# Two PE transposes of a graph-and-experts kernel turned by DVE in 32x32 blocks that DMAs carry to their partitions

## The chip, the cores and the metric

The kernel runs on one core of a Trainium2 chip. The metric is device microseconds (us) of one execution; a program on one core has no other core to wait for. Engines are named as in the profile: PE (matrix), PEld (its weight loads), DVE (vector), ACT (scalar), POOL (GpSimd), SP (the queue that issues most DMAs). Of the kernel before, three runs were timed; one further execution was taken with the hardware profiler, and every duration below comes from it.

## What is computed

`x` holds 128 batches of 128 nodes with 256 features, in fp32. The reference, cut to what matters:

```python
def gnn(h):                     # h = layernorm(x)
    msg_in   = (einsum('mn,bnd->bmd', origin * adj, h) + edge_bias)       * sigmoid(h @ gate_weight + bias_gate)
    msg_out  = (einsum('mn,bnd->bmd', origin.T * adj, h) + out_edge_bias) * sigmoid(h @ out_gate_weight + out_bias_gate)
    msg_loop = h * sigmoid(h @ loop_gate)
    return relu(msg_in + msg_out + msg_loop)

x1 = x + gnn(layernorm(x))
x2 = layernorm(x1)
w  = softmax(mean(x2, axis=0) @ Wr + br)               # one weight per node and expert, 8 experts
h1 = relu(bn(x2 @ W1[e] + b1[e]));  h2 = relu(bn(h1 @ W2[e] + b2[e]))
y  = x1 + sum_e w[:, e] * (h2 @ Wo[e] + bo[e])
```

The three messages of a batch are one product with a 128x128 **mixing matrix** (the gated in- and out-matrices and the gated identity, added up), on top of gated biases.

## The kernel before

**Stages.** The batches go in 32 groups of four. A first part, about two thirds of the time, walks the groups in *slots*: slot s makes x1 and x2 of group s (the graph part) while the two hidden layers of all eight experts run on group s-1. A second part reads the stored hidden activations back, weights them, and applies `Wo`; nothing of it is edited.

**Units.** A slot has eight units, u = 0 to 7, one for each expert. In unit u PE does `layer1` of expert u, then `layer2` of the expert two units earlier (in units 0 and 1, of experts 6 and 7 of the slot before). Each layer is 12 matmuls of 512 columns: high and low parts of the weights with the high part of the input (L977, L979), and the high weights with the low input (L984). Slots -1, 0, 1 and the last three are written out; the rest is a loop of two slots a turn.

**Order.** Each engine's order is written by hand: a function `slot(s, par)` per engine says what it does in which unit. Engines meet only at semaphores, and each runs strictly in its order. So an instruction that waits holds up all behind it on its engine or queue. In a unit:

- ACT applies batch norm and relu to the two halves of layer 1 and of layer 2 (L495).
- DVE splits layer 1's output into high and low parts (`split1`: L799, then L801). The split of unit u writes buffers that `layer2` of unit u-2 reads, so it waits for that layer, which PE does last in unit u.
- SP stores layer 2's output (`spill`, L315); ACT may not refill that buffer, two units later, before the store has landed.

Beside that, once a slot: layer norm 1 of the next group (ACT L528), its gate logits (DVE L743), sigmoid and mixing matrix (ACT L548 and L558, DVE L753 and L761); for the slot's own group the biases that seed two PSUM banks (`seed_in`, ACT L570; `seed_out`, DVE L768), the **mixing matrix transposed** by PE (L961, four 128x128 transposes into PSUM bank 6, copied out by ACT, L578), the **messages** (PE L969, on top of the seeds), x1 (DVE L775), layer norm 2 (`norm2`, ACT L539), and **x2 transposed** by PE (L951, eight 128x128 transposes into banks 6 and 7). From there ACT and DVE take the high and low parts `xh` (L519) and `xl` (L791), which `layer1` of the next slot reads.

What the places of these are in the slot, before:

| unit | what stands there |
|---|---|
| 0 | ACT seed_in; DVE split1, then seed_out; PE layer1, transposes of the mixing matrix, layer2 |
| 2 | PE layer1, messages, layer2; DVE x1 |
| 2 to 5 | gate logits of the next group |
| 4 | ACT norm2 |
| 6 | PE transposes of x2; ACT xh; DVE xl, then the mixing matrix of the next group |

The messages' code, whose waits matter here:

```python
def messages(s, par):
    pe.wait_ge(s_mixT, s + 1)
    pe.wait_ge(s_seed2, s + 1)
    for q in range(Q):
        ins = nc.tensor.matmul(out_ps[:, q], mixT[:, q * P:(q + 1) * P], h_ring[:, par, q, :], ...)
```

Of the kernel before, what the change touches and what calls it, by code (L numbers as in the profile page):

```python
# [11 lines left out]
P = 128  # L12
# [4 lines left out]
def adj_ffn_kernel(  # L17
# [42 lines left out]
    N_CONST, N_LATE = 9, 13  # L60
    N_WARM = 24
    assert N == P and D == W1.shape[2] == 2 * P and R == 512 and NQ == 32 and E == 8

# [3 lines left out]
    with ExitStack() as ctx:  # L67
# [54 lines left out]
        with ExitStack() as side_a:  # L122
            def sba(name, shape, dt=F32):
                return side_a.enter_context(nc.sbuf_tensor(name, shape, dt))

            x_ring = sba("x_ring", [P, 2, Q, D])
            h_ring = sba("h_ring", [P, 2, Q, D])
            x2_buf = sba("x2_buf", [P, Q, D])
            mix = sba("mix", [P, Q * P])
            mixT = sba("mixT", [P, Q * P])  # L130
            in_mat = sba("in_mat", [P, P])
            out_mat = sba("out_mat", [P, P])
            edge = sba("edge", [P, 2, D])
# [16 lines left out]
            xl = [sba("xl0", [P, HW], F32R), xl1]  # L150

        w_bcast = sb("w_bcast", [P, E, N])
# [38 lines left out]
        s_mix3 = sem("loop_gate_added")  # L191
        s_mixT_ps = sem("mixing_matrix_transposed")
        s_mixT = sem("mixing_matrix_ready")
        s_seed1 = sem("in_edge_bias_gated")
# [5 lines left out]
        s_acc = sem("x2_summed")  # L200
        s_xT = sem("x2_transposed")
        s_xh = sem("x2T_hi_ready")
# [74 lines left out]
        def w_cols(e):  # L277
# [10 lines left out]
                (1, 2): (11,), (1, 3): (12,), (1, 4): (13,), (1, 5): (14,), (1, 6): (15,)}  # L288
        GATES = {2: (0, 2), 3: (3, 5), 4: (6, 8), 5: (9, 11)}
        for u in range(E):  # L290
# [8 lines left out]
        def _(sp):  # L299
# [18 lines left out]
            def store_x1(s, par):  # L318
# [3 lines left out]
                             x_ring[:, par].rearrange("p q d -> p (q d)")).then_inc(s_x1st, 16)  # L322

            def load_z2(n, slot):
                sp.dma_start(z2d[:, slot, :],
                             z2_dram[bass.ds(n, 1), :, :].rearrange("a p c -> p (a c)")).then_inc(s_zd[slot], 16)
# [25 lines left out]
            def slot(s, par):  # L352
                u0 = (s - 1) * E
                for u in range(E):
                    if some(u0 + u - 2):
                        spill(u0 + u - 2, u % 2)
                    if u == 3 and some(s, NQ):
                        store_x1(s, par)
                    if u == 6 and some(s, NQ) and some(s + 2, NQ):

                        sp.wait_ge(s_x1st, s * 16 + 16)
                        sp.wait_ge(s_x2, s + 1)
                        load_x(s + 2, par)
                    for m in weights_due(W_LOAD, s, u):
                        load_w(m)
                    if u == 4 and at(s, NQ):

                        sp.wait_ge(s_x1st, NQ * 16)
                        sp.wait_ge(s_acc, NQ + 1)
                        sp.wait_ge(s_xT, NQ * KC)  # L370
                        sp.wait_ge(s_zst[0], NQ * 16)
# [98 lines left out]
        def _(act):  # L470
# [35 lines left out]
            def relu2(v, e):  # L506

                for c in range(KC):
# [3 lines left out]
                    relu(z2[:, e % 2, c * R:(c + 1) * R], 2 + c, 1, e, c).then_inc(s_z2, 1)  # L512

            def x_hi(t, par, c):

                act.wait_ge(s_xT, t * KC + c + 1)
                if some(t - 2):
                    act.wait_ge(s_l1, (t - 1) * (E * KC))
                nc.scalar.activation(xh[par][:, c * R:(c + 1) * R], bank[:, 7 - c, :], ACT.Copy).then_inc(s_xh, 1)  # L519

# [11 lines left out]
            def norm2(s, par):  # L532

                act.wait_ge(s_rs[1], s + 1)
                if some(s - 1):
                    act.wait_ge(s_acc, s + 1)
                    act.wait_ge(s_xT, s * KC)
                for q in range(Q):
# [11 lines left out]
            def mix_in(s, par):  # L550

                act.wait_ge(s_gate, s + 1)
                if some(s - 1):
                    act.wait_ge(s_mixT_ps, s)
                else:
# [16 lines left out]

            def copy_mixT(s):

                act.wait_ge(s_mixT_ps, s + 1)
                if some(s - 1):
                    act.wait_ge(s_msg, s)
                nc.scalar.activation(mixT[:], bank[:, 6, :], ACT.Copy).then_inc(s_mixT, 1)  # L578
# [8 lines left out]
            def slot(s, par):  # L587
                u0 = (s - 1) * E
                for u in range(E):
# [4 lines left out]
                    if some(u0 + u):  # L594
                        relu1(u0 + u, u)
                    if u == 0 and some(s, NQ):
                        copy_mixT(s)
# [11 lines left out]
                    if some(u0 + u - 2):  # L609
                        relu2(u0 + u - 2, (u - 2) % E)  # L610
                    if u in (2, 3) and some(s + 1, NQ):
                        norm1(s + 1, 1 - par, u - 2)
                    if u == 4 and some(s, NQ):
                        norm2(s, par)
                    if u == 6 and some(s + 1, NQ):
                        sigmoid(s + 1, 1 - par)
# [59 lines left out]
        def _(dve):  # L676
# [79 lines left out]
            def mix_loop(s, par):  # L756
# [5 lines left out]
                ins.then_inc(s_mix3, 1)  # L762

            def seed_out(s, par):

# [14 lines left out]
            def sum_x2(s):  # L780
# [4 lines left out]
                                        ALU.add).then_inc(s_acc, 1)  # L785

            def x_lo(t, par, c):

                dve.wait_ge(s_xh, t * KC + c + 1)
                cols = slice(c * R, (c + 1) * R)  # L790
                nc.vector.tensor_tensor(xl[par][:, cols], bank[:, 7 - c, :], xh[par][:, cols].bitcast(F32),  # L791
                                        ALU.subtract).then_inc(s_xl, 1)
# [11 lines left out]
            def slot(s, par):  # L804
                u0 = (s - 1) * E
                for u in range(E):
                    if u == 1 and some(s + 1, NQ):
                        stats_done(0, s + 1)
                    if u == 3 and some(s, NQ):
# [5 lines left out]
                    if u == 3 and some(s, NQ):  # L815
                        mean_var(1, mv2[:, par])
                    if u == 0 and some(s, NQ):
                        seed_out(s, par)
                    if u == 0 and some(s + 1, NQ):
                        dve.wait_ge(s_x[1 - par], half_count(s + 1, 1 - par))  # L820
                        stats(0, x_ring[:, 1 - par], s + 1)
                    if u == 2 and some(s, NQ):
                        make_x1(s, par)
                        dve.wait_ge(s_x1, s + 1)
                        stats(1, x_ring[:, par], s)
                    if u in GATES and some(s + 1, NQ):
# [5 lines left out]
                    if u == 6 and some(s, NQ):  # L832
                        x_lo(s, par, 0)
                        x_lo(s, par, 1)
# [4 lines left out]
                    if u == 6 and some(s + 1, NQ):  # L839
                        mix_out(s + 1, 1 - par)  # L840
                        mix_loop(s + 1, 1 - par)
                    if at(s, NQ):
                        softmax(u)
# [23 lines left out]
            def softmax(u):  # L867
# [6 lines left out]
                if u == 3:  # L874
# [6 lines left out]
                    dve.wait_ge(s_x1st, NQ * 16)  # L881
                    dve.wait_ge(s_xT, NQ * KC)
                    nc.vector.tensor_tensor(w_diag[:], ident[:, None, :].to_broadcast([P, E, N]),
# [40 lines left out]
        def _(pe):  # L924
# [20 lines left out]

            def x_transposes(t, c):

                if c == 0:
                    pe.wait_ge(s_x2, t + 1)
                for q in range(Q):  # L950
# [3 lines left out]

            def mix_transposes(s):

                pe.wait_ge(s_mix3, s + 1)
                if some(s - 1):
                    pe.wait_ge(s_xl, s * KC)
                for q in range(Q):  # L960
# [89 lines left out]
            def slot(s, par):  # L1050
                u0 = (s - 1) * E
                for u in range(E):
                    if some(u0 + u):
                        layer1(s - 1, 1 - par, u, u0 + u)
                    if u == 0 and some(s, NQ):
                        mix_transposes(s)
                    if u == 2 and some(s, NQ):
# [3 lines left out]
                    if u == 6 and some(s, NQ):  # L1061
                        if at(s, 0):
                            pe.wait_ge(s_setup, 4)
                        x_transposes(s, 0)
                        x_transposes(s, 1)
                    if at(s, NQ):
# [76 lines left out]
```

## Time and profile before

| | |
|---|---|
| median of three runs | 2264.69 us (2263.77 to 2265.12) |
| the profiled execution's own time | 2264.49 us |
| its span, from the first to the last instruction | 2262.7 us |
| busy: PE, DVE, ACT, POOL | 99%, 72%, 62%, 6% of the span |
| granted PE clock, mean | 0.993 |
| DMA engines, mean busy share in a stretch of the first part | 29% |

The profile gives busy time by engine and by line, the chain of waits that ended last, the timeline of each engine in any stretch, and what each DMA queue issued. A PE matmul's record is longer than the time until the next one starts, since matmuls overlap; what PE pays for a piece of work is read from the distance between starts.

### The profile page before, as it was taken

The numbers are of one execution on the slowest core, as the hardware profiler recorded it, in microseconds if no ns is written. First come the engines' busy times: TensorE is split into PE (matmuls) and PEld (weight loads), VectorE is DVE, ScalarE is ACT, GpSimd is POOL, SyncE is SP. The second block draws the span as 40 slices with busy tenths as digits, with TensorE's granted clock in tenths as the row PEclk, the third lists the DMA queues.
The fourth block names the chain that finished last, engine by engine and source line by source line (L and its number), as shares of the span: only waits on it lengthen the run. The fifth ranks groups of instructions, "written<-read, shape, count | busy, mean of one in ns | idle before, by whom it ended". The sixth has DMA issues, their size and how long they took to land.

```text
span 2262.7 us, 34647 instructions
## 1 busy us (share of the span) xinstructions
PE 2231.3 (99%) x10974; PEld 1885.9 (83%) x10974; DVE 1631.4 (72%) x2891; ACT 1413.5 (62%) x2047; POOL 126.4 (6%) x268
## 2 busy tenths in 40 slices
PE   5999999999999999999999999999999999999999
PEld 4888888888888888888888888878888888888888
DVE  7766666666666666666666666647888888889887
ACT  4777666776676766777677766665545454545454
POOL 2100001000010000100010000000000000000000
PEclk7999999999999999999999999999999999999999
DMA  3323223232232322232232322246777777777775
GB/s 117 123 115 116 111 102 121 111 121 103 110 121 103 120 111 105 118 118 114 102 121 111 115 108 112 109 168 204 228 240 232 236 230 238 232 236 237 237 236 176
DMA packets 125361, 343.09 MB, mean 152 GB/s; under 512 B 11498, under 2 KB 51602, under 8 KB 125330
## 3 DMA queue, kind: packets, MB, share of 16 engines
q1 hardware_dynamic: 123762, 341.78, 42.9%
q10 hardware_dynamic: 1568, 0.92, 0.2%
q8 instruction: 17, 0.28, 0.1%
q14 instruction: 14, 0.11, 0.0%
HBM read 174.88 MB, written 167.77 MB: 151 GB/s over the span
## 4 chain that ended last, share of the span: by engine, by line
PE 97%; DVE 0%; ACT 0%; issue 0%; DVEq 0%
PE bank L1097 21%; PE bank L977 20%; PE bank L979 20%; PE bank L984 20%; PE bank L1105 11%; PE bank L969 2%; PE bank L951 1%; PE bank L961 1%; DVE h1l L801 0%; DVE h1h L799 0%; ACT x_buf L539 0%; DVE w_parts L710 0%; PE bank L1014 0%; PE bank L1033 0%; ACT h2h L585 0%
## 5 line engine op out<-in xcount | busy, mean ns | idle before, releaser
L495 ACT ACTIVATE z<-bank,bn_shift,bn_scale 128x512 f32<-128x512 f32 x1024 | 785.6, 777 | 458.8 <-PE bank L984 455.8
L799 DVE CAST h1h<-z 128x1024 fp32r<-128x1024 f32 x256 | 177.4, 693 | 511.8 <-PE bank L984 509.1
L1097 PE MATMUL bank<-w_parts,h2h 128*128 128x512 f32 x2048 | 512.8, 392 | 0.0
L585 ACT ACTIVATE h2h<-z2d 128x1024 fp32r<-128x1024 f32 x256 | 271.1, 1059 | 299.8 <-PE bank L1105 251.4
L1097 PEld LDWEIGHTS bank<-w_parts,h2h 128*128 128x128 f32 x2048 | 368.4, 189 | 65.9
L977 PE MATMUL bank<-h1h,w_parts 128*128 128x512 f32 x1024 | 411.0, 401 | 0.4 <-ACT z L495 0.4
L977 PE MATMUL bank<-xh,w_parts 128*128 128x512 f32 x1024 | 399.6, 390 | 0.7 <-ACT xh L519 0.7
L979 PE MATMUL bank<-h1h,w_parts 128*128 128x512 f32 x1024 | 399.4, 390 | 0.0
L979 PE MATMUL bank<-xh,w_parts 128*128 128x512 f32 x1024 | 399.1, 390 | 0.0
L864 DVE TENSOR_TENSOR h2l<-z2d,h2h 128x1024 fp32r<-128x1024 f32 x256 | 313.0, 1223 | 82.3 <-ACT h2h L585 82.1
L801 DVE TENSOR_TENSOR h1l<-z,h1h 128x1024 fp32r<-128x1024 f32 x256 | 313.9, 1226 | 8.7
L984 PE MATMUL bank<-xl,w_parts 128*128 128x512 f32 x1024 | 316.0, 390 | 0.0
L984 PE MATMUL bank<-h1l,w_parts 128*128 128x512 f32 x1024 | 315.3, 389 | 0.0
L856 DVE TENSOR_TENSOR z2d<-z2d,w_bcast 128x1024 f32<-128x1024 f32 x256 | 311.7, 1218 | 4.7 <-DMA z2d<-z_scratch 4.2
L1105 PEld LDWEIGHTS bank<-w_parts,h2l 128*128 128x128 f32 x2048 | 279.4, 190 | 19.9
L1105 PE MATMUL bank<-w_parts,h2l 128*128 128x256 f32 x2048 | 285.6, 282 | 0.0
L977 PEld LDWEIGHTS bank<-xh,w_parts 128*128 128x128 f32 x1024 | 192.8, 188 | 41.0 <-ACT xh L519 1.1
L984 PEld LDWEIGHTS bank<-h1l,w_parts 128*128 128x128 f32 x1024 | 192.2, 188 | 41.1
L979 PEld LDWEIGHTS bank<-xh,w_parts 128*128 128x128 f32 x1024 | 192.8, 188 | 39.9
L984 PEld LDWEIGHTS bank<-xl,w_parts 128*128 128x128 f32 x1024 | 192.5, 188 | 40.0
L977 PEld LDWEIGHTS bank<-h1h,w_parts 128*128 128x128 f32 x1024 | 192.4, 188 | 39.0 <-issue 1.4
L979 PEld LDWEIGHTS bank<-h1h,w_parts 128*128 128x128 f32 x1024 | 192.6, 188 | 37.8
(93 smaller groups left out, 1393.2 us busy)
## 6 DMA issues: line engine op xcount, KB each, us to landing
z_scratch<-z SPq DMA_DIRECT2D x256, 512.0 KB, 2.6
z2d<-z_scratch SPq DMA_DIRECT2D x256, 512.0 KB, 4.1
x_ring<-in_x_dram SPq DMA_DIRECT2D x32, 512.0 KB, 4.2
x_scratch<-x_ring SPq DMA_DIRECT2D x32, 512.0 KB, 3.4
x_in<-x_scratch SPq DMA_DIRECT2D x32, 512.0 KB, 4.8
out_dram<-x_out SPq DMA_DIRECT2D x31, 512.0 KB, 4.8
w_raw<-in_L_ffn_W_dram SPq DMA_DIRECT2D x16, 256.0 KB, 2.9
w_raw<-in_L_ffn_Wo_dram SPq DMA_DIRECT2D x8, 256.0 KB, 3.5
```

The source lines that it names most:

```text
L495: return nc.scalar.activation(z, bank[:, b, :], ACT.Relu, bias=bn_shift[:, layer, i:i + 1], scale=bn_scale[:, layer, i:i + 1])
L585: nc.scalar.activation(h2h[:, e % 2, :], z2d[:, e % ZRING, :], ACT.Copy).then_inc(s_h2h, 1)
L799: nc.vector.tensor_copy(h1h[:, par], z1[:, par]).then_inc(s_h1h, 1)
L801: nc.vector.tensor_tensor(h1l[:, par], z1[:, par], h1h[:, par].bitcast(F32), ALU.subtract).then_inc(s_h1l, 1)
L856: nc.vector.tensor_tensor(z, z, w_bcast[:, e:e + 1, :].to_broadcast([P, KC * Q, N]), ALU.mult).then_inc(s_zw, 1)
L864: nc.vector.tensor_tensor(h2l[:, e % 2, :], z2d[:, e % ZRING, :], h2h[:, e % 2, :].bitcast(F32), ALU.subtract).then_inc(s_h2l, 1)
L969: ins = nc.tensor.matmul(out_ps[:, q], mixT[:, q * P:(q + 1) * P], h_ring[:, par, q, :], start=False, stop=True, skip_group_check=True)
L977: nc.tensor.matmul(dst, w_at(w_hi, n, e, c, h), hi[:, rows], start=(c == 0), stop=False)
L979: nc.tensor.matmul(dst, w_at(w_lo, n, e, c, h), hi[:, rows], start=False, stop=False)
L984: ins = nc.tensor.matmul(dst, w_at(w_hi, n, e, c, h), lo[:, rows], start=False, stop=(c == KC - 1))
L1097: nc.tensor.matmul(bank[:, first + q, :].rearrange("p (k d) -> p k d", d=D), h2h[:, e % 2, cols], w_parts[:, :, 2, o:o + D], start=False, ...
L1105: ins = nc.tensor.matmul(bank[:, first + q, 0:D], h2l[:, e % 2, cols], w_hi[:, 2, o:o + D], start=False, stop=(e == E - 1 and c == KC - 1) ...
```

## The change

x2 and the mixing matrix are no longer turned by PE, except for the first group's. DVE turns each 32x32 block in place among its partitions (`turn_blocks`, `turn_mix`: one instruction each, into `x2_blocks` and `mix_blocks`), and 16 DMAs each, issued by SP, carry block row i and block column j to partitions 32j to 32j+31 of `x2T` and `mixT` (`move_blocks`, `move_mix`). A DMA of x2 moves 32 partitions x 8 pieces of 32 fp32, one of the mixing matrix 32 x 4 such pieces. `xh` and `xl` are then taken from `x2T` in SBUF, and ACT's copy of the transposed mixing matrix out of PSUM is gone. The waits follow: the messages wait for the move (`s_md`) in place of ACT's copy.

The order is changed with it. The messages go from unit 2 to unit 1, x1 with them, and `norm2` from unit 4 to 3; gate logits end in unit 4, sigmoid and mixing matrix stand in unit 5. The x2 turn stands in unit 4 on DVE and its move in unit 4 on SP; the mix move in unit 6 on SP, ahead of the load of a later group; `xh` and `xl` in unit 7. `seed_out` stays where it was, behind `split1` of unit 0.

```diff
+            def move_blocks(s):
+                if some(s - 2):
+                    sp.wait_ge(s_xl, s * KC)
+                sp.wait_ge(s_xb, s)
+                for i in range(NB):
+                    for j in range(NB):
+                        src = x2_blocks[i * BLK:(i + 1) * BLK, :].rearrange("p (k d) -> p k d", d=P)
+                        dst = x2T[j * BLK:(j + 1) * BLK, :].rearrange("p (k n) -> p k n", n=P)
+                        sp.dma_start(dst[:, :, i * BLK:(i + 1) * BLK],
+                                     src[:, :, j * BLK:(j + 1) * BLK]).then_inc(s_xd, 16)
+            def move_mix(s):
+                sp.wait_ge(s_msg, s)
+                sp.wait_ge(s_mt, s)
...
# SP, slot
-                    if u == 3 and some(s, NQ):
+                    if u == 2 and some(s, NQ):
                         store_x1(s, par)
+                    if u == 4 and some(s - 1) and some(s, NQ):
+                        move_blocks(s)
+                    if u == 6 and some(s) and some(s + 1, NQ):
+                        move_mix(s + 1)
...
# ACT, slot
-                    if u == 6 and some(s, NQ):
+                    if u == 7 and some(s - 1) and some(s, NQ):
                         x_hi(s, par, 0)
                         x_hi(s, par, 1)
+                    if u == 2 and some(s + 1, NQ):
+                        norm1(s + 1, 1 - par, 0)
+                    if u == 3 and some(s, NQ):
+                        norm2(s, par)
...
-                    if u == 6 and some(s + 1, NQ):
+                    if u == (6 if at(s, 0) else 5) and some(s + 1, NQ):
                         sigmoid(s + 1, 1 - par)
                         mix_in(s + 1, 1 - par)
...
+            def turn_mix(s):
+                dve.wait_ge(s_mix3, s + 1)
+                if some(s - 2):
+                    dve.wait_ge(s_md, (s - 1) * MOVED)
+                nc.vector.transpose(mix_blocks[:], mix[:]).then_inc(s_mt, 1)
+            def turn_blocks(s):
+                dve.wait_ge(s_x2, s + 1)
+                if some(s - 2):
+                    dve.wait_ge(s_xd, (s - 1) * MOVED)
+                nc.vector.transpose(x2_blocks[:], x2_buf[:].rearrange("p q d -> p (q d)")).then_inc(s_xb, 1)
...
# PE
             def messages(s, par):
-                pe.wait_ge(s_mixT, s + 1)
+                if some(s - 1):
+                    pe.wait_ge(s_md, s * MOVED)
+                else:
+                    pe.wait_ge(s_mixT, 1)
                 pe.wait_ge(s_seed2, s + 1)
...
-                    if u == 0 and some(s, NQ):
-                        mix_transposes(s)
-                    if u == 2 and some(s, NQ):
+                    if u == 0 and at(s, 0):
+                        mix_transposes()
+                    if u == 1 and some(s, NQ):
                         messages(s, par)
```

**What moved on PE, units 0 to 2 of a slot in the loop.** `xh` and `xl` rows are layer 1, `h1h` and `h1l` rows layer 2; `loop_gate_added` is the finished mixing matrix, `edge_bias_seeded` the end of `seed_out`, `mixing_blocks_moved` the landing of the 16 DMAs. Before, the end of layer 1 in unit 0 and what follows it:

```order
L984 MATMUL bank<-xl,w_parts 128x512 x2
L957 REGISTER_ALU
L959 REGISTER_ALU [waits loop_gate_added]
L961 MATMUL bank<-ident,mix 128x128 [waits x2T_lo_ready]
L961 MATMUL bank<-ident,mix 128x128 x3
L1001 REGISTER_ALU
L1006 ISA [waits h1_hi_ready]
```

With the change, the end of layer 1 in unit 1 and what follows it:

```order
L1066 MATMUL bank<-xl,w_parts 128x512 x2
L1046 REGISTER_ALU
L1049 REGISTER_ALU [waits mixing_blocks_moved]
L1051 MATMUL bank<-h_ring,mixT 128x256 [waits edge_bias_seeded]
L1051 MATMUL bank<-h_ring,mixT 128x256 x3
L1088 ISA [waits h1_hi_ready]
```

The four transposes between the layers of unit 0 are gone, and the messages, which stood between the layers of unit 2, now stand between those of unit 1.

**What moved on SP, from unit 4 to unit 6 of the same slot.** Each `z_scratch` row is a spill and waits for layer 2's relu; before, four spills and then the load of a later group:

```order
L315 DMA z_scratch<-z 128x1024
L361 ISA
L301 ISA [waits x2_ready,x1_stored]
L301 DMA x_ring<-in_x_dram 128x4x256
L314 ISA
```

With the change, from the spill of unit 4 on:

```order
L337 REGISTER_ALU
L343 DMA x2T<-x_blocks 32x8x32 [waits x2_blocks_turned,x2T_lo_ready]
L343 DMA x2T<-x_blocks 32x8x32 x15
L324 ISA
L325 ISA [waits layer2_relu]
L325 DMA z_scratch<-z 128x1024
L324 ISA
L325 ISA [waits layer2_relu]
L325 DMA z_scratch<-z 128x1024
L354 DMA mixT<-mix_blocks 32x4x32 [waits mixing_blocks_turned,messages_ready]
L354 DMA mixT<-mix_blocks 32x4x32 x15
L398 ISA
```

Behind that stands the load of the later group: it and the spills of units 5 and 7 now queue behind 16 DMA issues each.

## Rows read from the trace of the kernel before

**Rows 1.** The page: busy by engine (us, share, instructions), and the chain that ended last.

```profile
PE 2231.3 (99%) x10974; PEld 1885.9 (83%) x10974; DVE 1631.4 (72%) x2891; ACT 1413.5 (62%) x2047; POOL 126.4 (6%) x268
...
PE 97%; DVE 0%; ACT 0%; issue 0%; DVEq 0%
```

**Rows 2.** PE timeline, three stretches: start us, us, line, operation, count, [idle before].

```profile
47.17 0.60 PE L961 MATMUL bank<-ident,mix 128*128 128x128 f32 x4
...
916.32 1.03 PE L951 MATMUL bank<-ident,x_buf 128*128 128x128 f32 x8
...
917.43 0.40 PE L979 MATMUL bank<-h1h,w_parts 128*128 128x512 f32 x1
...
928.10 0.60 PE L961 MATMUL bank<-ident,mix 128*128 128x128 f32 x4
...
928.77 0.40 PE L979 MATMUL bank<-h1h,w_parts 128*128 128x512 f32 x1
...
931.31 0.39 PE L977 MATMUL bank<-xh,w_parts 128*128 128x512 f32 x1
...
934.03 0.39 PE L977 MATMUL bank<-h1h,w_parts 128*128 128x512 f32 x1
...
1501.11 0.38 PE L1024 MATMUL bank<-br_sb,ones 1*128 1x8 f32 x2 [0.33 <-DVE featT L870]
```

**Rows 3.** Groups by line, all of the span: shapes, count, busy us, mean ns.

```profile
L951 PE MATMUL bank<-ident,x_buf 128*128 128x128 f32 x256 | 34.1, 277 | 9.5 <-ACT x_buf L539 9.5
...
L784 DVE TENSOR_TENSOR acc<-acc,x_buf 128x1024 f32<-128x1024 f32 x32 | 39.0, 1219 | 0.0
```

**Rows 4.** DVE timeline, four stretches.

```profile
45.07 1.14 DVE L761 SCALAR_TENSOR_TENSOR mix<-ident,gates,mix 128x128 f32<-128x128 f32 x4
...
93.62 1.66 DVE L768 SCALAR_TENSOR_TENSOR bank<-edge,gates,bank 128x256 f32<-128x256 f32 x4
...
931.51 0.70 DVE L799 CAST h1h<-z 128x1024 fp32r<-128x1024 f32 x1 [2.85 <-PE bank L984]
...
933.38 1.66 DVE L768 SCALAR_TENSOR_TENSOR bank<-edge,gates,bank 128x256 f32<-128x256 f32 x4
...
1500.63 0.42 DVE L870 TENSOR_SCALAR featT<-bank 128x256 f32<-128x256 f32 x1
```

**Rows 5.** SP timeline, the start and one slot: start us, us of issue, transfer.

```profile
2.65 1.19 SPq L345 DMA_DIRECT2D bn_rows<-in_L_ffn_m_dram  x1
...
7.12 0.42 SPq L345 DMA_DIRECT2D wr_sb<-in_L_ffn_Wr_dram  x1
7.59 0.37 SPq L345 DMA_DIRECT2D br_sb<-in_L_ffn_br_dram  x1
...
903.86 0.33 SPq L315 DMA_DIRECT2D z_scratch<-z  x1
```

**Rows 6.** DMA issues of the span: count, KB each, median us to landing.

```profile
z_scratch<-z SPq DMA_DIRECT2D x256, 512.0 KB, 2.6
...
x_ring<-in_x_dram SPq DMA_DIRECT2D x32, 512.0 KB, 4.2
...
adj_sb<-in_adj_dram SPq DMA_DIRECT2D x1, 64.0 KB, 2.0
```

**Rows 7.** DMA queues, 8.1 to 8.8 us: packets, MB, share of 16 engines.

```profile
q1 hardware_dynamic: 312, 0.02, 31.2%
```

**Rows 8.** ACT timeline, one slot.

```profile
916.52 0.78 ACT L495 ACTIVATE z<-bank,bn_shift,bn_scale 128x512 f32<-128x512 f32 x1 [0.59 <-PE bank L984]
917.20 1.08 ACT L519 ACTIVATE xh<-bank 128x512 fp32r<-128x512 f32 x2
```

**Rows 9.** Stretches at the start: us, busy by engine, then granted PE clock, DMA share, GB/s.

```profile
14.20:15.70 1.50, 0.00 (x0) 0.00 (x0) 1.50 (x6) 0.68 (x2) 0.00 (x0) 1.00 0.19 66
15.70:17.00 1.30, 0.00 (x0) 0.00 (x0) 1.30 (x6) 0.99 (x2) 0.00 (x0) 0.50 0.16 38
...
42.50:46.40 3.90, 3.90 (x9) 3.13 (x10) 3.14 (x10) 3.66 (x10) 0.00 (x0) 0.50 0.04 13
```

More of the change, by code:

```diff
@@ L61, in adj_ffn_kernel @@
     N_WARM = 24
+    BLK = 32
+    NB = P // BLK
+    MOVED = NB * NB * 16
     assert N == P and D == W1.shape[2] == 2 * P and R == 512 and NQ == 32 and E == 8
@@ L322, in store_x1 @@
                              x_ring[:, par].rearrange("p q d -> p (q d)")).then_inc(s_x1st, 16)
+            def move_blocks(s):
[11 more added lines that the diff above has]
+                sp.wait_ge(s_mt, s)
+                for i in range(NB):
+                    for j in range(NB):
+                        src = mix_blocks[i * BLK:(i + 1) * BLK, :].rearrange("p (q n) -> p q n", n=P)
+                        dst = mixT[j * BLK:(j + 1) * BLK, :].rearrange("p (q m) -> p q m", m=P)
+                        sp.dma_start(dst[:, :, i * BLK:(i + 1) * BLK],
+                                     src[:, :, j * BLK:(j + 1) * BLK]).then_inc(s_md, 16)
             def load_z2(n, slot):
@@ L552, in mix_in @@
                 act.wait_ge(s_gate, s + 1)
-                if some(s - 1):
-                    act.wait_ge(s_mixT_ps, s)
+                if some(s - 2):
+                    act.wait_ge(s_mt, s - 1)
+                elif some(s - 1):
+                    act.wait_ge(s_mixT_ps, 1)
                 else:
@@ L571, in seed_in, with copy_mixT @@
                 ins.then_inc(s_seed1, 1)
[L573 to L577, printed above, removed]
+            def copy_mixT():
+                act.wait_ge(s_mixT_ps, 1)
                 nc.scalar.activation(mixT[:], bank[:, 6, :], ACT.Copy).then_inc(s_mixT, 1)
@@ L610, in slot @@
                         relu2(u0 + u - 2, (u - 2) % E)
[L611 to L614, printed above, removed]
-                    if u == 6 and some(s + 1, NQ):
+                    if u == 2 and some(s + 1, NQ):
+                        norm1(s + 1, 1 - par, 1)
+                    if u == (6 if at(s, 0) else 5) and some(s + 1, NQ):
                         sigmoid(s + 1, 1 - par)
@@ L762, in mix_loop @@
                 ins.then_inc(s_mix3, 1)
+            def turn_mix(s):
+                dve.wait_ge(s_mix3, s + 1)
+                if some(s - 2):
+                    dve.wait_ge(s_md, (s - 1) * MOVED)
+                nc.vector.transpose(mix_blocks[:], mix[:]).then_inc(s_mt, 1)
             def seed_out(s, par):
@@ L808, in slot @@
                         stats_done(0, s + 1)
-                    if u == 3 and some(s, NQ):
+                    if u == 7 and some(s - 1) and some(s, NQ):
+                        x_lo(s, par, 0)
+                        x_lo(s, par, 1)
+                    if u == 2 and some(s, NQ):
                         stats_done(1, s)
@@ L814, in slot @@
                         mean_var(0, mv1[:, 1 - par])
-                    if u == 3 and some(s, NQ):
+                    if u == 2 and some(s, NQ):
                         mean_var(1, mv2[:, par])
@@ L825, in slot @@
                         stats(1, x_ring[:, par], s)
+                    if u == 4 and some(s - 1) and some(s, NQ):
+                        turn_blocks(s)
                     if u in GATES and some(s + 1, NQ):
@@ L831, in slot @@
                         bn_second()
-                    if u == 6 and some(s, NQ):
-                        x_lo(s, par, 0)
-                        x_lo(s, par, 1)
+                    if u == 6 and at(s, 0):
+                        first_x_lo(0)
+                        first_x_lo(1)
                     if u == 7 and some(s, NQ):
@@ L838, in slot @@
                         weight_lo(m)
-                    if u == 6 and some(s + 1, NQ):
+                    if u == (6 if at(s, 0) else 5) and some(s + 1, NQ):
                         mix_out(s + 1, 1 - par)
                         mix_loop(s + 1, 1 - par)
+                        if some(s):
+                            turn_mix(s + 1)
                     if at(s, NQ):
@@ L953, in x_transposes, with mix_transposes @@
                 ins.then_inc(s_xT, 1)
[L955 to L959, printed above, removed]
+            def mix_transposes():
+                pe.wait_ge(s_mix3, 1)
                 for q in range(Q):
@@ L1054, in slot @@
                         layer1(s - 1, 1 - par, u, u0 + u)
-                    if u == 0 and some(s, NQ):
-                        mix_transposes(s)
-                    if u == 2 and some(s, NQ):
+                    if u == 0 and at(s, 0):
+                        mix_transposes()
+                    if u == 1 and some(s, NQ):
                         messages(s, par)
@@ L1060, in slot @@
                         bn_transposes()
[L1061 to L1065, printed above, removed]
+                    if u == 6 and at(s, 0):
+                        pe.wait_ge(s_setup, 4)
+                        x_transposes(0)
+                        x_transposes(1)
                     if at(s, NQ):
```

50 lines of the change are left out of this document (37 added, 13 removed).

## The prediction

> **What bounds the kernel now.** I read the page first, then PE's timeline through one slot, then DVE, ACT and SP in the same slot. PE is busy for 99% of the span and holds 97% of the chain that ended last [rows 1]: it is the bound, so work taken off it counts in full and a wait put on it costs in full. Idle time elsewhere costs nothing until PE meets it. In the timeline PE's starts follow one another without a gap: 12 matmuls of 512 columns from 931.31 to 934.03 [rows 2] are 0.227 us each, 2.72 us a layer and 5.44 a unit. A slot takes 46.65 us: the first instruction of the seeding stands at 93.62 in slot 2 and at 933.38 eighteen slots later [rows 4].
>
> I call E(u) the moment PE is through unit u. DVE's split of unit u waits for it. At E(0) = 931.31 PE starts the next layer 1 [rows 2], and the split's cast starts at 931.51 [rows 4]: 0.20 us after. From the cast to `seed_out` it is 1.87 us, and `seed_out` takes 1.66, so it ends at 935.04 = E(0) + 3.73 [rows 4]. Before, the messages stand behind layer 1 of unit 2, at E(0) + 8.16, over 4 us later. That distance is what the change spends.
>
> **What is removed.** In the group of eight x2 transposes the records last 277 ns each [rows 3], but the start distances give what PE pays: from the first transpose at 916.32 to the second matmul behind them at 917.43 are 1.11 us, less one matmul of 0.227: 0.88 us, 0.11 each. For the four of the mixing matrix 928.10 to 928.77 gives 0.44, and the 11 matmuls after that up to 931.31 take 2.54 in place of 2.49, so 0.05 more [rows 2]. Together 1.38 us a slot, in 31 slots (the first group keeps its transposes): **-42.7 us**. Bounds: 41.1 without the 0.05, 43.1 with the few hundredths by which the matmuls just ahead are stretched. ACT's copy of 0.6 us a slot goes too and is worth nothing, as PE does not wait for it.
>
> The Trainium skill, page TensorE: Matmul & The Clock Gate, Part 4 (PE-mode transpose), gives about 275 ns for a 128x128 transpose in one kernel's context. The records' 277 ns agree with it, but priced so, 12 x 31 transposes would be 102 us; the starts show that a stream of them costs 0.11 each, and the measurement decides.
>
> **What is added on PE's path.** With the change the messages stand in unit 1 behind layer 1, which ends at E(0) + 2.72. But `seed_out` still stands behind the split of unit 0 and still ends at E(0) + 3.73, since nothing ahead of it on DVE or PE from E(0) on has moved. So PE waits. A waiting PE starts 0.06 us after the DVE instruction that releases it (1500.63 + 0.42 to 1501.11) [rows 4, 2], and the first weight load is then no longer hidden: 0.11 us by the distance of the transposes, which load weights as often. 3.73 + 0.06 + 0.11 - 2.72 = 1.18 us, in 31 slots **+36.6 us**. Bounds: 1.07 if the load stays hidden (33.2), 1.26 if a load costs a full 0.19 (39.1). Behind the messages wait layer 2 of unit 1, the split, x1 and all of the slot: it shifts as a whole.
>
> **Slot 1 pays more.** Its mixing matrix is made in slot 0, where PE idles. DVE ends it at 45.07 + 1.14 = 46.21 [rows 4]; the turn of 512 columns at half of the 1.22 us of a 1024-column pass [rows 3] ends at 46.9. Sixteen issues 0.47 apart (7.12 to 7.59) [rows 5] put the last at 53.9, and with 2.0 us to landing, as for the smallest timed transfer [rows 6], the messages may start at 55.9. PE is there at 47.17 + 2.72 = 49.9 [rows 2]: 6.0 us idle, 1.2 of them already counted: +4.8. After an idle stretch the granted clock fell here from its upper to its lower level (2.4 to 1.2 GHz): PE was still at 1.00 in 14.20 to 15.70, in which it did nothing, and at 0.50 after; it was given back behind 42.50 to 46.40, through which PE worked at 0.50 [rows 9]. Those 3.9 us at half speed would lose 2.0. I take both, **+6.8 us**; the lower bound is 3.3, with issues 0.37 apart (0.33 as for a spill [rows 5], and 0.04 between) and no fall.
>
> **What I cost at nothing, and its cover.**
> *The x2 move.* It starts behind the split of unit 4: E(4) + 0.20 + 1.87, then the turn. Its kind is not in the trace; I take 1.22 us, one pass over 1024 columns [rows 3], and twice that as the bound. Counted to E(6), 10.88 later, the turn ends at -7.6, the last of 16 issues starts at -7.5 + 15 x 0.47 = -0.5, and lands at +1.5. ACT wants it behind the relu of unit 7: 2.72 for the layer, 0.20 to wake, 0.68 for the first relu half's successor [rows 8], so at +3.6; its pair of copies takes 1.08 [rows 8], and PE wants those at +5.2, where its next weights load. Spare: 2.6 us. **The cover is gone when issues are more than 0.64 us apart** (0.56 with the slow turn).
> *The DMA engines.* In a stretch filled mostly with 32-byte pieces 312 packets took 31.2% of 16 x 0.7 us [rows 7], 11 ns each. The 256 pieces of 128 bytes for each engine would be some 3 us by that estimate and the mixing matrix half that, spread over some 9 us: below the issue time. They would only bind at over 37 ns a piece.
> *SP.* The spill of unit 3 is ready at about E(6) - 4.4 but queued until 0.0; with 2.6 to land [rows 6] its buffer is free at +2.9, and ACT writes it behind the copies, at +4.7. The mix move runs from about +1.4 to E(7) + 3.5 and lands at +5; the messages want it at E(7) + 9.2. The group load behind it lands 4.2 us later [rows 6], at E(7) + 7.8; DVE's statistics want it at + 9.2.
> *DVE and ACT.* DVE gains 1.22 + 0.65 us a slot of work and was busy 72% of the span [rows 1]; the chain turn, logits, sigmoid, mixing matrix ends near E(6), under the mix move's spare. If the turns took twice as long, logits and sigmoid would be a few tenths later, still under it.
>
> **The sum.** -42.7 + 36.6 + 6.8 = +0.7 on the profiled execution's 2264.49 us, which is 0.2 below the median of the runs: **2265 us**. With all bounds in one direction: -43.1 + 33.2 + 3.3 = -6.6, and -41.1 + 39.1 + 6.8 = +4.8, to which 2 come if issues are 0.6 apart in slot 1: 2258 to 2271. That is this case's own range.
>
> **Rivals.**
> *The x2 move comes late (slower).* One place, the copies into `xh` in unit 7; it decides from 0.64 us an issue on, or 37 ns a piece. The price is 15 x (d - 0.64) x 31 us: nothing at 0.64, 28 us at 0.70, 167 us at 1.0 (2432 us), and 274 at the 1.23 that the slowest issue at the start would mean (1.19) [rows 5]. For it: the transfers, SBUF to SBUF in pieces of 128 bytes, have no row here, and 16 in a row were issued nowhere but at the start. Against it: the load of 256 pieces of 32 bytes, as many pieces as here, was issued in 0.42, and the next came 0.47 after it [rows 5].
> The Trainium skill, page DMA: Bandwidth & Descriptors, Rules for kernel authors, says to coalesce many small transfers, since under 64 KB one pays mostly overhead; these are of 32 and 16 KB. The issues at the start, 0.47 apart, show overhead that overlaps.
> *The seeding is no wait (faster).* If the messages did not wait for `seed_out`, as they would not had it moved ahead of the split, PE would save the 42.7, less at most the 6.8 of slot 1: 2229 us. Against it stands that `seed_out` is still behind `split1` of unit 0, whose wait for layer 2 the 0.20 us in the rows shows; for it, only that a split might start sooner if layer 2 ended sooner, and it doesn't.
>
> **How the numbers follow.** Forecast 0.72, late move 0.20, no seeding wait 0.08. What a measurement of this kernel can tell from no change is about 0.2%, 4.5 us: 2260 to 2269. The forecast's own spread lies two thirds inside it (0.48), the rest on both sides (0.12 each). The first rival is slower (0.19) in all but its first few us (0.01); the second is faster (0.08). That makes 0.20 faster, 0.49 same, 0.31 slower. For the range I take the forecast's own 2258 to 2271 with a little at its lower end, and above it the nearer half of the late move, up to 0.73 us an issue (+42): 2255 to 2306. It leaves out the further half of the late move (0.09), the no-wait case (0.08) and a few hundredths of the forecast's edges.
>
> **What would show it.** Right: on PE a wait of some 1.2 us ahead of the messages, ended by DVE's L826, 30 times; one of some 6 us in slot 1, ended by DMA, with a lower clock behind it; seeds of successive slots 46.45 us apart against 46.65; SP's moves 0.47 an issue; no PE wait for `xh`. Wrong: slots above 47 us with PE or ACT waiting for the x2 move, or slots near 45.3 us with no wait at the messages.

## The result and the profile after

The changed kernel is slower: 2351.80 us median of four runs (2349.13 to 2353.28) against 2264.68 us of the kernel before (2263.77 to 2265.12), a ratio of 1.0384 [1.037, 1.0399]. The forecast was 2265, its range ended at 2306. The profiled execution took 2351.27 us, its span is 2349.3 us against 2262.7, with a mean granted PE clock of 0.983 against 0.993.

The page of the changed kernel, busy time by engine, then the chain that ended last, by engine and by line [rows 1]:

```profile
PE 2227.8 (95%) x10602; PEld 1858.3 (79%) x10602; DVE 1695.9 (72%) x2953; ACT 1390.5 (59%) x2016; POOL 125.4 (5%) x268
...
PE 61%; SPq 27%; issue 4%; DVE 3%; DMA 3%; ACT 0%; DVEq 0%; ACTq 0%
```

PE fell from 99% busy to 95%, and from 97% of the chain to 61%. What came into the chain is a queue, SP's, with 27% of the span: `move_blocks` and `move_mix`. The kernel has a second bound in its first part now, one that no engine's busy share shows, as issues are not counted as busy.

PE's timeline: slot 1, then two successive slots of the loop.

```profile
58.62 3.78 PE L1051 MATMUL bank<-h_ring,mixT 128*128 128x256 f32 x8 [8.26 <-DMA mixT<-mix_blocks]
...
892.18 1.99 PE L1051 MATMUL bank<-h_ring,mixT 128*128 128x256 f32 x8 [2.38 <-DMA mixT<-mix_blocks]
893.81 0.58 PE L1059 MATMUL bank<-h1h,w_parts 128*128 128x512 f32 x1
...
928.96 0.61 PE L1066 MATMUL bank<-h1l,w_parts 128*128 128x512 f32 x2
929.69 0.49 PE L1059 MATMUL bank<-xh,w_parts 128*128 128x512 f32 x1
...
932.53 0.39 PE L1059 MATMUL bank<-h1h,w_parts 128*128 128x512 f32 x1
...
937.52 0.61 PE L1066 MATMUL bank<-xl,w_parts 128*128 128x512 f32 x2
940.53 2.91 PE L1051 MATMUL bank<-h_ring,mixT 128*128 128x256 f32 x8 [2.40 <-DMA mixT<-mix_blocks]
942.88 0.99 PE L1059 MATMUL bank<-h1h,w_parts 128*128 128x512 f32 x1
```

The messages wait 2.4 us in every slot, and what ends the wait is not `seed_out` but the last of the 16 transfers into `mixT`. `seed_out` of this slot had ended at 937.32 + 1.66 = 938.98, and the messages start at 940.53. Two successive slots have the same wait, but in the second the eight messages take 2.91 us in place of 1.99. The same stretch of both slots, 7.2 us long around the messages (us, busy by engine, then granted PE clock, DMA share, GB/s):

```profile
889.60:896.80 7.20, 4.82 (x22) 3.90 (x22) 2.44 (x7) 1.22 (x2) 0.00 (x0) 1.00 0.65 219
938.00:945.20 7.20, 4.80 (x15) 3.75 (x15) 2.39 (x7) 0.78 (x1) 0.00 (x0) 0.76 0.66 224
```

Behind the second wait the granted clock was at the lower of its two levels (1.2 of 2.4 GHz) for a while (0.76 on average); PE got through 15 matmul records there in place of 22.

SP's timeline, slot 1 and one slot of the loop (start, us from the first issue's start to the last one's end, transfers), and DVE's in the same slot:

```profile
46.94 10.40 SPq L354 DMA_DIRECT2D mixT<-mix_blocks  x16
...
916.49 10.44 SPq L343 DMA_DIRECT2D x2T<-x_blocks  x16
927.21 0.98 SPq L325 DMA_DIRECT2D z_scratch<-z  x2
928.30 10.88 SPq L354 DMA_DIRECT2D mixT<-mix_blocks  x16
```

```profile
915.16 1.24 DVE L850 STREAM_TRANSPOSE x_blocks<-x_buf 128x1024 f32<-128x1024 f32 x1
...
923.40 0.71 DVE L820 STREAM_TRANSPOSE mix_blocks<-mix 128x512 f32<-128x512 f32 x1
...
937.32 1.66 DVE L826 SCALAR_TENSOR_TENSOR bank<-edge,gates,bank 128x256 f32<-128x256 f32 x4
```

Sixteen issues take 10.4 to 10.9 us: 0.65 to 0.68 us each, where the prediction had 0.47. DVE had the mixing matrix turned at 924.11. But SP was still with the x2 transfers until 926.93, then with two spills that had queued behind them, and began the mix move at 928.30, 4.2 us after the turn. It needed 10.9 us for it, and PE had been at the messages since 937.97 (two matmuls of 0.227 us from 937.52 on).

The DMA table has what the prediction took for the landing (2.0 us; median of all, last column), and the waits name a second, smaller loss: `xh` waits for the x2 transfers too.

```profile
x2T<-x_blocks SPq DMA_DIRECT2D x496, 32.0 KB, 2.0
...
mixT<-mix_blocks SPq DMA_DIRECT2D x496, 16.0 KB, 1.8
```

```profile
PE bank L1051 <- DMA mixT<-mix_blocks: 81.0, 31, 8.3
...
ACT xh L562 <- DMA x2T<-x_blocks: 24.7, 31, 1.7
...
PE bank L1059 <- ACT xh L562: 3.6, 12, 1.0
```

(Engine and line, what it waited for: us in all, times, longest.) In the slot shown ACT's 0.7 us reach PE in the layer from 929.69 on: behind the two matmuls at 928.96, 0.227 us each, it was due at 929.41, and its successor starts at 932.53, 3.12 us later in place of 2.72: 0.40 us lost.

**Where 86.6 us of span went**, by the starts of the seeding in successive slots. Before, 46.65 us a slot. After, undisturbed slots of the loop take 48.37, which is 1.72 more: 2.56 at the messages (940.53 against 937.97), 0.40 at `xh` and 0.1 in the first matmuls behind the waits, less the 1.33 us that the removal gives back (measured below). Over the 29 intervals from slot 2 to 31 that makes 50 us. Ten of these intervals are of 50.0 us and two of 49.3, by the clock: 18 us. Slot 1 took 53.76 in place of 43.57: 10 us. The rest, 8 us, lies in and behind the last slot. Its messages wait 2.45 us and then run at a granted clock of 0.55. Behind it SP's queue costs PE once more: a spill stands behind the 16 x2 issues and four loads, ACT waits for its store, PE waits 2.29 us for ACT, and the granted clock falls to 0.53 for the next 3.6 us.

```profile
1571.93 2.79 ACT L532 ACTIVATE z<-bank,bn_shift,bn_scale 128x512 f32<-128x512 f32 x4 [4.45 <-DMA z_scratch<-z]
```

```profile
1572.85 0.71 PE L1059 MATMUL bank<-h1h,w_parts 128*128 128x512 f32 x1 [2.29 <-ACT z L532]
```

### The profile page after: what moved, and what is told of

Same layout as the page of the kernel before. It is cut to its first block, busy times and chain, and to the rows that moved or that the text cites. A ratio compares the mean times of both kernels' runs of the same rounds, so it can differ in the third digit from the quotient of the medians.

```text
span 2349.3 us, 34983 instructions
## 1 busy us (share of the span) xinstructions
PE 2227.8 (95%) x10602; PEld 1858.3 (79%) x10602; DVE 1695.9 (72%) x2953; ACT 1390.5 (59%) x2016; POOL 125.4 (5%) x268
## 4 chain that ended last, share of the span: by engine, by line
PE 61%; SPq 27%; issue 4%; DVE 3%; DMA 3%; ACT 0%; DVEq 0%; ACTq 0%
PE bank L1178 20%; SPq L343 13%; SPq L354 13%; PE bank L1186 10%; PE bank L1059 9%; PE bank L1061 9%; PE bank L1066 9%; PE bank L1051 3%; DMA mixT<-mix_blocks 2%; DVE x_blocks L850 2%; SPq L325 1%; DVE h1h L873 1%; DMA z_scratch<-z 0%; DVE h1l L875 0%; DVEq L793 0%
## 5 line engine op out<-in xcount | busy, mean ns | idle before, releaser
L532 ACT ACTIVATE z<-bank,bn_shift,bn_scale 128x512 f32<-128x512 f32 x1024 | 764.8, 775 | 490.6 <-PE bank L1066 361.6
L1059 PEld LDWEIGHTS bank<-h1h,w_parts 128*128 128x128 f32 x1024 | 196.1, 191 | 45.4 <-issue 4.1
L1061 PEld LDWEIGHTS bank<-h1h,w_parts 128*128 128x128 f32 x1024 | 195.7, 191 | 41.2
```

The lines of the kernel that those rows point to most:

```text
L532: return nc.scalar.activation(z, bank[:, b, :], ACT.Relu, bias=bn_shift[:, layer, i:i + 1], scale=bn_scale[:, layer, i:i + 1])
L1059: nc.tensor.matmul(dst, w_at(w_hi, n, e, c, h), hi[:, rows], start=(c == 0), stop=False)
L1061: nc.tensor.matmul(dst, w_at(w_lo, n, e, c, h), hi[:, rows], start=False, stop=False)
```

## The experiments

Theory A: SP's queue is the bound. An issue between two SBUF tiles takes SP 0.65 us, so that x2 move, spills and mix move in a row end after PE has reached the messages. Rival B: the messages in unit 1 cost what the seeding makes them wait. Under A two things are still to be told apart: where the price of an issue comes from, and whether the prediction's other terms hold once SP is out of the way.

**1. `seed_out` ahead of `split1` in unit 0.**

```diff
+                    if u == 0 and some(s, NQ):
+                        seed_out(s, par)
                     if some(u0 + u):
                         split1(u0 + u, u % 2)
...
-                    if u == 0 and some(s, NQ):
-                        seed_out(s, par)
```

> seed_out stands ahead of split1 in unit 0, nothing else is edited. Theory A (SP is a serial queue: 16 issues 0.65 us apart for x2, two spills, 16 issues 0.68 apart for the mixing matrix, and the last of these lands 2.4 us after PE reached the messages): seed_out ends some 2 us sooner, yet the messages still wait 2.4 us for the mixing matrix's transfer; time as the changed kernel, 2352 us within 4. Rival B (the messages in unit 1 cost what the seeding makes them wait, 1.2 us a slot): 31 x 1.2 = 37 us less, 2315.

2353.5 us (2351.6 to 2354.5), as the changed kernel. `seed_out` now starts at 935.13, before the split of unit 0, and ends at 936.79. The messages wait as before:

```profile
935.13 1.66 DVE L826 SCALAR_TENSOR_TENSOR bank<-edge,gates,bank 128x256 f32<-128x256 f32 x4
```

```profile
942.38 1.99 PE L1051 MATMUL bank<-h_ring,mixT 128*128 128x256 f32 x8 [2.39 <-DMA mixT<-mix_blocks]
```

B falls for the kernel as it stands: the seeding's wait is there, but inside a longer one.

**2. x2 turned sooner, its transfers around the spill of unit 4.**

```diff
-                    if u == 4 and some(s - 1) and some(s, NQ):
-                        turn_blocks(s)
                     if u in GATES and some(s + 1, NQ):
                         gate_logits(s + 1, 1 - par, *GATES[u])
+                    if u == 3 and some(s - 1) and some(s, NQ):
+                        turn_blocks(s)
...
+                    if u == 4 and some(s - 1) and some(s, NQ):
+                        move_blocks(s, (0, 1))
                     if some(u0 + u - 2):
                         spill(u0 + u - 2, u % 2)
...
                     if u == 4 and some(s - 1) and some(s, NQ):
-                        move_blocks(s)
+                        move_blocks(s, (2, 3))
```

> DVE turns x2 in unit 3 behind the gate logits, about 4 us sooner; SP issues the first eight x2 transfers ahead of the spill of unit 4 and the other eight behind it. seed_out stays where the change has it. Theory A: SP is through the x2 move about 3 us sooner, the mix move starts as soon as its turn is done (E(6) + 0.2) and lands about 1 us before PE reaches the messages; PE's wait for it (2.4 us) goes, and the wait for seed_out of 1.2 us shows in its place: at least 1.3 x 31 = 40 us less, up to 58 if the slots with a lower clock go too, 2294 to 2312. Rival B: nothing changes in what the messages wait for, 2352.

2269.3 us (2268.8 to 2270.0), a ratio of 1.002 [1.0011, 1.003] to before and 82 us under the changed kernel, with the same instructions. PE's messages in two successive slots:

```profile
894.83 1.99 PE L1053 MATMUL bank<-h_ring,mixT 128*128 128x256 f32 x8 [0.90 <-DVE bank L828]
...
941.29 1.99 PE L1053 MATMUL bank<-h_ring,mixT 128*128 128x256 f32 x8 [0.90 <-DVE bank L828]
```

What ends the wait is now DVE's `seed_out` (L828), 30 times in the list of waits (slot 0, where it did so before, is one), and a slot takes 46.46 us: the kind of wait, and within 0.01 us the slot, that the prediction had for the changed kernel. The row puts the idle time at 0.90 us; by the slots, with the first weight load behind it, the wait costs 1.14 (experiment 3). The gain was larger than expected (82 us, not 40 to 58). I had priced the wait at the messages alone; the 0.40 us at `xh` went as well, so that a slot gained 1.91 and not 1.3 (55 us over 29). The disturbed intervals went too (18), and 8 us in and behind the last slot and 1 in the first two.

**3. Both edits.**

> Both edits: seed_out ahead of split1 in unit 0, x2 turned in unit 3 with its transfers around the spill of unit 4. Theory A: neither wait is left at the messages in the repeated slots; slots of 45.3 us and no fall of the clock in them; only slot 1 keeps its wait of about 8 us and the lower clock behind it: 2264.5 - 42.7 + 12 = 2234 us within 6. Rival B: 2315, as with seed_out moved alone.

2237.9 us (2237.0 to 2238.0), a ratio of 0.9881 [0.9865, 0.9898]: faster than before. Slot 1 still waits 8.50 us, slots 2 and 3 wait 0.64 and 0.74; from slot 4 on nothing waits at the messages but in the last slot (0.4 us), and slots take 45.3 us:

```profile
1011.89 1.95 PE L1053 MATMUL bank<-h_ring,mixT 128*128 128x256 f32 x8
...
1057.23 1.89 PE L1053 MATMUL bank<-h_ring,mixT 128*128 128x256 f32 x8
```

SP's timeline of that slot shows how close it is:

```profile
1032.33 5.21 SPq L343 DMA_DIRECT2D x2T<-x_blocks  x8
1037.83 0.35 SPq L325 DMA_DIRECT2D z_scratch<-z  x1
1038.29 5.20 SPq L343 DMA_DIRECT2D x2T<-x_blocks  x8
1043.77 1.34 SPq L325 DMA_DIRECT2D z_scratch<-z  x2
1045.22 10.54 SPq L354 DMA_DIRECT2D mixT<-mix_blocks  x16
```

From 1032.33 to 1055.76 SP issues almost without a pause. The last transfer begins some 0.6 us before that and lands 1.8 later, at about 1057.0; the messages start at 1057.23.

**4. The price of an issue, by itself.** Series of 16, each with its own line. No engine works beside them but PE in the first, for 3.3 us:

> The changed kernel with series of 16 issues ahead of its first slot, each series waited for, on an otherwise nearly idle chip; results of the kernel stay, its time grows by the series and is not compared. SP, from one SBUF tile to another: the x2 form (32 partitions, 8 pieces of 128 bytes each), the mix form (32 x 4 pieces), 32 x 1 piece, 32 rows of 1 KB, the x2 form without change of partitions, 128 rows of 256 bytes, 128 partitions x 2 pieces of 128 bytes; then the x2 form on SP and on ACT's queue at once. Theory A1 (a price per issue, whatever is moved): 0.65 us for every series of 32 partitions. A2 (a price per piece): 256 pieces 0.65, 128 pieces about 0.4, 32 pieces near 0.33. A3 (traffic of the busy kernel slows the issues): 0.47 here in place of 0.65. With two queues at once: 0.65 on each if the price is the queue's own, up to 1.3 on each if something behind both sets it.

SP's series in the order of the expectation, the last one with ACT's queue at the same time:

```profile
10.75 10.55 SPq L396 DMA_DIRECT2D x2T<-x_ring  x16
22.70 10.24 SPq L400 DMA_DIRECT2D x2T<-x_ring  x16
34.20 10.06 SPq L404 DMA_DIRECT2D x2T<-x_ring  x16
45.45 10.32 SPq L407 DMA_DIRECT2D x2T<-x_ring  x16
57.08 10.47 SPq L411 DMA_DIRECT2D x2T<-x_ring  x16
68.96 10.21 SPq L416 DMA_DIRECT2D x2T<-x_ring  x16
80.45 10.60 SPq L420 DMA_DIRECT2D x2T<-x_ring  x16
92.43 10.54 SPq L396 DMA_DIRECT2D x2T<-x_ring  x16
```

```profile
92.44 10.91 ACTq L574 DMA_DIRECT2D x_blocks<-x_ring  x16
```

A1 holds: 0.63 to 0.66 us an issue, whether 4 or 32 KB are moved, in 32 or 256 pieces, on 32 or 128 partitions, with or without change of partitions. The rest of the core stood still from the second series on, so it is not the kernel's traffic (A3), and it is not the pieces (A2). Two queues at once pay 0.66 (SP) and 0.68 (ACT), where SP alone pays 0.66, so the time is the queue's own. The Trainium skill, page DMA: Bandwidth & Descriptors, section Issuing engines are not separate DMA queues, says that issuing from several engines saves only sequencer time, usually small beside the transfer. That it is the sequencer's time agrees with these rows. Small it is not here: an issue takes 0.65 us beside some 2 us to landing, and while the transfers overlap, the issues add up: 32 of them take SP 21.3 us of a slot.

**5. Why the rows at the start had shown 0.47.** Series of 16 with one piece of 128 bytes on each of 32 partitions, by where they read and write:

> The changed kernel with series ahead of its first slot, 32 rows of 128 bytes each, 16 issues on SP, each series waited for: SBUF to SBUF, DRAM to SBUF, SBUF to DRAM; then twelve issues of the three kinds in turn, each on a line of its own. If the price goes by where a transfer reads and writes: 0.65 us for SBUF to SBUF, 0.46 for loads (as at the program's start), 0.37 to 0.5 for stores, and in the mixed run the interval changes from issue to issue. If it goes by the backlog of the queue: 0.65 in all three series.

```profile
10.14 10.12 SPq L389 DMA_DIRECT2D x2T<-x_ring  x16
21.44 7.29 SPq L392 DMA_DIRECT2D x2T<-in_adj_dram  x16
29.92 7.34 SPq L395 DMA_DIRECT2D x_scratch<-x_ring  x16
38.29 0.51 SPq L389 DMA_DIRECT2D x2T<-x_ring  x1
38.85 0.58 SPq L392 DMA_DIRECT2D x2T<-in_adj_dram  x1
39.47 0.51 SPq L389 DMA_DIRECT2D x2T<-x_ring  x1
```

The route sets it: 0.63 us an issue from SBUF to SBUF, 0.46 with DRAM at either end. The start of the program, where the prediction took its 0.47, issues loads from DRAM only [rows 5]. That holds for series of one kind. Issued in turn, the kinds follow one another 0.55 to 0.64 apart, once 0.85, so the extra time does not belong cleanly to one issue; why two ends in SBUF cost more is open.

**6. Slot 1.** Kernel 3, with the mixing matrix of slot 1 transposed by PE as that of slot 0:

```diff
-                    if u == 0 and at(s, 0):
-                        mix_transposes()
+                    if u == 0 and at(s, 0, 1):
+                        mix_transposes(s)
...
-                    if u == 6 and some(s) and some(s + 1, NQ):
+                    if u == 6 and some(s - 1) and some(s + 1, NQ):
                         move_mix(s + 1)
```

with ACT's copy and the counts of the waits to match.

> As the kernel with both edits, and the mixing matrix of slot 1 is transposed by PE and copied by ACT too, as that of slot 0; DVE and the DMAs take it from slot 2 on. If slot 1's wait of 8.5 us for 16 issues in an idle queue, and the lower clock behind it (messages 3.8 us in place of 1.9, the next matmuls 1.3 more), are its whole price: 2237.9 - 11.5 = 2226 us within 3. Rival: the wait moves to slot 2, whose transfer then stands behind the late weight work of slots 0 and 1, and little is gained, 2235.

2227.5 us (2226.4 to 2228.0), a ratio of 0.9835 [0.9818, 0.9851]. The wait is gone:

```profile
50.62 1.89 PE L1057 MATMUL bank<-h_ring,mixT 128*128 128x256 f32 x8
94.54 1.99 PE L1057 MATMUL bank<-h_ring,mixT 128*128 128x256 f32 x8 [1.21 <-DMA mixT<-mix_blocks]
```

The rival was right in a small part: slot 2 now waits 1.2 us, where it waited 0.64 in experiment 3. This is the fastest version of the study, 37 us under the kernel before.

**7. One half at a time.** Kernel 3 with only x2 by DVE and DMA (PE transposes the mixing matrix in every slot), and with only the mixing matrix by DVE and DMA (PE transposes x2 in unit 6, and `xh` and `xl` read PSUM again). In both the edit takes out the turn, the move and its waits and lets the first group's code run in every slot:

```diff
# only x2
-                    if u == 6 and some(s) and some(s + 1, NQ):
-                        move_mix(s + 1)
...
-                    if u == 0 and at(s, 0):
-                        mix_transposes()
+                    if u == 0 and some(s, NQ):
+                        mix_transposes(s)
...
# only the mixing matrix
-                    if u == 3 and some(s - 1) and some(s, NQ):
-                        turn_blocks(s)
...
-                    if u == 6 and at(s, 0):
+                    if u == 6 and some(s, NQ):
...
-                        x_transposes(0)
-                        x_transposes(1)
+                        x_transposes(s, 0)
+                        x_transposes(s, 1)
```

> As the kernel with both edits, but the mixing matrix is transposed by PE in every slot (four transposes in unit 0, ACT copies them out; the messages stay in unit 1), so that SP issues 16 transfers a slot and not 32. Theory A with the prediction's price of 0.88 us for eight transposes: 2264.5 - 31 x 0.88 = 2237 us within 4, slots of 45.75 us, no wait at the messages and no dear slot 1. Rival: the copy by ACT comes late for the messages in unit 1 and PE waits there, 2250 or more.

> The mirror: x2 is transposed by PE in unit 6 of every slot, as before the change, and read by ACT and DVE from PSUM; only the mixing matrix goes by DVE and 16 DMAs. seed_out ahead of split1, messages in unit 1. Theory A with the prediction's price of 0.44 + 0.05 us for four transposes, and slot 1's wait: 2264.5 - 15.2 + 11.5 = 2261 us within 4, slots of 46.15 us, no wait at the messages from slot 3 on. Rival: the mix move alone is late without a queue ahead of it, slots above 46.65 and a time above 2270.

Only x2: 2237.1 us (2236.4 to 2237.3), a ratio of 0.9877 [0.986, 0.9893]. Only the mixing matrix: 2260.7 us (2259.6 to 2262.1), 0.9983 [0.9973, 0.9993]. The messages of two successive slots, with x2 alone and then with the mixing matrix alone:

```profile
597.64 1.89 PE L1050 MATMUL bank<-h_ring,mixT 128*128 128x256 f32 x8
643.39 1.89 PE L1050 MATMUL bank<-h_ring,mixT 128*128 128x256 f32 x8
```

```profile
889.68 1.89 PE L1043 MATMUL bank<-h_ring,mixT 128*128 128x256 f32 x8
935.83 1.89 PE L1043 MATMUL bank<-h_ring,mixT 128*128 128x256 f32 x8
```

Slots of 45.75 us with x2 alone, and of 46.15 with the mixing matrix alone: the removals are worth 0.90 and 0.50 us a slot, and there is no wait at the messages in either loop. With 16 issues a slot SP is no bound, whichever 16 they are. x2 alone takes as long as both moves together (2237.9, experiment 3): from the messages of slot 0 to those of slot 4 both take 10.7 us longer, by the waits of slots 1 to 3 and the lower clock of slot 1, and from there to slot 31 10.7 us less. Experiment 6 takes slot 1's wait out and is the better of the three.

## Why the prediction was wrong

**The step that failed** is the price of an issue on SP, and with it the cover of the mix move. The prediction took 0.47 us from a row of loads and said of the mix move that it runs "from about +1.4 to E(7) + 3.5 and lands at +5; the messages want it at E(7) + 9.2", a spare of 4.2 us. Measured, the x2 issues took 10.4 us in place of 7.5, and the mix issues 10.9 in place of 7.5: together 6.3 later. That is 2.1 more than the spare. In the slot shown, where E(6) is 923.97 (929.41 less a unit of 5.44), the messages start at E(6) + 16.56, 1.9 later than the E(7) + 9.2 of the prediction (E(6) + 14.6). The edit of experiment 2, which changes nothing but when x2 is turned and when SP issues its transfers, took 82 of the 87 us away; that shows the queue to be the cause, and experiments 4 and 5 show its price.

**The rival named the price, and not the place.** "Late x2 move" was to decide from 0.64 us an issue on, and at the 0.65 of the x2 issues it did: `xh` was late and PE lost 0.40 us a slot there, 12 us in all, over twice what its formula gives (5 us at 0.65). The larger loss lies elsewhere. The formula had followed one move to its own consumer. The second move stood behind the first in the same queue and pays for both, 31 issue steps in a row and not 15, and the messages are its consumer. The prediction had the start of the mix move depend on the x2 move, but never asked at which interval the *second* cover ends: 4.2 us over some 31 intervals, 0.14 above 0.47, at 0.61, sooner than the 0.64 of the first.

**Removed, -42.7: right.** 0.90 and 0.50 us a slot (experiment 7) where the prediction had 0.88 and 0.49; both together 1.33 (46.65 to 45.32, experiment 3) where it had 1.38. The two halves alone add up to 1.40; where the other 0.07 went no run shows. The start distances gave the price; the records' 277 ns would have given over twice as much.

**Seeding, +36.6: right in size, but hidden.** With SP out of the way the messages wait 0.90 us for `seed_out` and slots take 46.46 (experiment 2); without that wait 45.32. That is 1.14 us a slot against 1.18. In the changed kernel the wait lies inside the longer one, and taking it away brought nothing (experiment 1). The place of `seed_out` was worth 31 us only once SP was out of the way.

**Slot 1, +6.8: too small.** PE idled 8.26 us, not 6.0, since its 16 issues cost 10.4 us and not 7.5. The clock fell there as foreseen: it was granted at 0.50 from 58.60 to 62.40, and the messages took 3.78 us in place of 1.89. The interval behind it was 10.2 us longer than before in all, 11.5 if the removal is counted; the prediction had 8.0 with the seeding's share.

**The clock in the loop was not foreseen,** as no wait of that length was. Ten of 29 intervals lost 1.65 us and two 0.9 behind a wait of 2.4 us that the others had too. No slot of the loop lost it with a wait of 0.90 (experiment 2). The rows show the level, not what picks the slot; that stays open.

**Costed at nothing, and rightly:** turns of 1.24 and 0.71 us (1.22 and 0.65 were taken), landings of 2.0 and 1.8, the DMA engines (a median landing of 2.0 us leaves no room for a backlog).

**Costed at nothing, with covers that failed:** the load of the later group and the spills, both behind the slower queue. DVE waits 144 us for the load in all (2.7 before), and ACT waits 50 times, 128 us, for a store to free its buffer (never before). In the loop PE waits for neither, by spare on DVE and ACT and not by the cover that the prediction had named. Behind the last slot it waits once, the 2.29 us shown above.

## What to carry to other kernels

Cost a queue like an engine: count every issue between a producer and its last consumer, multiply by the price of an issue of the same route, and give each move behind it its own cover and its own break-even. A row prices only its own kind, and a load from DRAM is not a move between two SBUF tiles. And a wait that turns out harmless may only be shorter than another: moving `seed_out` was worth 0 us before the queue was mended and 31 us after.

## What the runs showed of the hardware

In series of 16, an issue between SBUF tiles took 0.63 to 0.68 us of the issuing queue, whatever the size from 4 to 32 KB (experiment 4), and one of 4 KB with DRAM at an end 0.46 (experiment 5). SP took 0.66 with and without ACT issuing beside it, ACT 0.68. A DVE pass that turns 32x32 blocks of fp32 took 1.24 us for 1024 columns, about as long as an addition of that size (1.22 [rows 3]), and 0.71 for 512. A PE wait of 2.4 us was followed by the lower clock in 10 of 29 slots fully and in two partly, one of 0.90 us in none.
